# TensorE adds the causal mask in every search for the row maxima; query and key parts stored by dimension, stacks loaded in runs

## What was changed

In the searches of all sixteen groups, a product at the diagonal is followed by a second one, of the identity with a 128 x 128 bf16 mask, that accumulates into its last 128 columns, and VectorE reduces these tiles with the plain maximum. With it come further edits: query and key parts are stored with the dimension ahead of the head, so that a stack is loaded by 6 transfers in place of 12, while a block's unit is stored by two in place of one and the biases of queries and keys are loaded by eight in place of two; ScalarE evicts the query and key projections of blocks 2 to 5 in place of VectorE; the chain of the moments on GpSimd is planned in three parts; the projections of later blocks are placed elsewhere; and the cost model, and with it the order on every engine, is altered.

```diff
--- before.py
+++ after.py
@@ -29,6 +29,8 @@
 VW = 32
 PARTS = 3
 TERMS = [(0, 0), (0, 1), (0, 2), (1, 0), (1, 1), (2, 0)]
+
+RUNS = [(0, 3), (3, 2), (5, 1)]
 KS = len(TERMS) * HD
 KM = KS + PARTS
 PSLOTS = 4
...
@@ -198,8 +203,12 @@
     PLAN.add("pool", place, ns, ns + 60, task, needs, None, frees)
 
 
-def on_sp(place, dma_ns, task, needs=()):
-    PLAN.add("sp", place, 70, dma_ns, task, needs)
+def on_sp(place, dma_ns, task, needs=(), issues=1):
+    PLAN.add("sp", place, ISSUE_NS * issues, dma_ns, task, needs)
+
+
+
+ACT_EVICTS = (2, 3, 4, 5)
 
 
 def plan_projection(n, places):
@@ -219,7 +228,10 @@
         for i in range(CC):
             on_pe(place + 0.3 * i, 870, ("qk", n, u, i), [("copy_xT", n, i)], ("qk", n, u) if i == 0 else None)
         needs = [("qk", n, u, 1)] + ([("part2", (k - 2) // (2 * CC), UNITS[(k - 2) % (2 * CC)])] if k >= 2 else [])
-        on_dve(place - 1, 560, ("evict_qk", n, u), needs, ("qk", n, u))
+        if n in ACT_EVICTS:
+            on_act(place - 1, CH, ("evict_qk", n, u), needs, ("qk", n, u), 1)
+        else:
+            on_dve(place - 1, 560, ("evict_qk", n, u), needs, ("qk", n, u))
         needs = [("evict_qk", n, u)] + ([("store_parts", n - 1, u)] if n else [])
         on_act(place + 1.5, CH, ("part0", n, u), needs)
         if n < 2:
@@ -228,7 +240,7 @@
             on_pool(place + 1.5, 1160, ("rest", n, u), [("part0", n, u)])
         on_act(place + 2.5, CH, ("part1", n, u), [("rest", n, u)])
         on_pool(place + 3, 1160, ("part2", n, u), [("part1", n, u)])
-        on_sp(place + (4 if n >= NC else 1), 1920, ("store_parts", n, u), [("part2", n, u)])
+        on_sp(place + (4 if n >= NC else 1), 1920, ("store_parts", n, u), [("part2", n, u)], 2)
     for w in range(2):
         place = p["v", w]
         for t in range(2):
...
@@ -267,12 +280,14 @@
                ([("store", prev)] if prev is not None else []), ("z", m, w))
         for t in (2 * w, 2 * w + 1):
             on_dve(a["bn1"] + 0.3 * t, 335, ("bn1", m, t), [("add_z", m, w)])
-            on_act(a["xn"] + 0.5 * t, C, ("xn", m, t), [("mom1", m)], None, 2)
+            on_act(a["xn"] + 0.5 * t, C, ("xn", m, t), [("mom1", m, 2)], None, 2)
             on_act(a["scaled"] + 0.5 * t, C, ("scaled", m, t), [("inv", m), ("xn", m, t)], None, 2)
             on_dve(a["bn2"] + 0.3 * t, 335, ("bn2", m, t), [("z2", m, w)])
-            on_act(a["out"] + 0.5 * t, C, ("out", m, t), [("mom2", m)], None, 2)
+            on_act(a["out"] + 0.5 * t, C, ("out", m, t), [("mom2", m, 2)], None, 2)
         on_pool(a["xnb"] + w, 1190, ("xnb", m, w), [("xn", m, 3)])
-    on_pool(a["mom1"], 3600, ("mom1", m), [("bn1", m, t) for t in range(TPC)])
+    for part in range(3):
+        on_pool(a["mom1"], 1200, ("mom1", m, part), [("bn1", m, t) for t in range(TPC)] + (
+            [("mom1", m, part - 1)] if part else []))
     on_dve(a["amax"], 1200, ("amax", m), [("xn", m, t) for t in range(TPC)])
     on_pool(a["scale"] - 1, 250, ("scale", m), [("amax", m)])
     on_dve(a["inv"] - 1, 300, ("inv", m), [("scale", m)])
...
@@ -295,7 +312,7 @@
     on_act(place - 2, CH, ("copy_w", m), [("w", m)], ("w", m))
 for n in range(NC, BLOCKS):
     b, j = n // NC - 1, n % NC
-    plan_projection(n, [NSTEP * G * b + 1 + (8 * j + k) * 3.7 for k in range(8)])
+    plan_projection(n, [NSTEP * G * b + 14 + (8 * j + k) * 4.15 for k in range(8)])
 
 
 for m in range(BLOCKS - NC):
@@ -305,6 +322,8 @@
 
 
 LATE = 18
+
+ADDED_MASK = tuple(range(GROUPS))
 work = np.cumsum([150 + (CH if kc < c else (i + 1) * P) for c, h, i, kc in MAXT])
 base = np.cumsum([0] + [width(s % NSTEP)[1] + 60 for s in range(2 * NSTEP)])
 for g in range(GROUPS):
@@ -314,8 +333,10 @@
     for t, (c, h, i, kc) in enumerate(MAXT):
         cols = CH if kc < c else (i + 1) * P
         needs = [("stacks", g, c)] if t == 0 or MAXT[t - 1][0] != c else []
-        on_pe(places[t], cols * 0.4167 + 3, ("sc", g, t), needs, ("sc", g, t))
-        on_dve(places[t], cols * 1.043 + 65, ("take", g, t), [("sc", g, t)], ("sc", g, t))
+        diagonal = kc == c
+        on_pe(places[t], cols * 0.4167 + 3 + 56 * (diagonal and g in ADDED_MASK), ("sc", g, t), needs, ("sc", g, t))
+        on_dve(places[t], cols * 1.043 + (150 if diagonal and g not in ADDED_MASK else 65), ("take", g, t),
+               [("sc", g, t)], ("sc", g, t))
         if t in MAX_END:
             k = NC * g + c
             on_dve(places[t], 150, ("collect", g, c), [("take", g, t)] + (
@@ -336,7 +357,7 @@
         if g >= 2:
             needs.append(("exp", g - 2, K_LAST[c], HG - 1))
         place = (-30, -24, -18, -11)[c] if g == 0 else 4 + 4 * c if g == 1 else NSTEP * (g - 2) + K_LAST[c] + 1
-        on_sp(place, 3900, ("stacks", g, c), needs)
+        on_sp(place, 2900, ("stacks", g, c), needs, 2 * len(RUNS))
         needs = [("store_v", NC * (g // G) + c, w) for w in range(2)]
         if g >= 2:
             needs.append(("pv", g - 2, NSTEP - 1))
@@ -377,7 +400,7 @@
 
 def transformer_layer(nc, x, Wq, bq, Wk, bk, Wv, bv, Wo, bo, wq8_words, wscale, fbias, out):
 
-    qk_parts = [nc.dram_tensor(f"{n}_parts", [B * C, NC, PARTS, CH], BF16).ap() for n in "qk"]
+    qk_parts = [nc.dram_tensor(f"{n}_parts", [GROUPS, NC, PARTS, HD, HG, CH], BF16).ap() for n in "qk"]
     v_scratch = nc.dram_tensor("v_scratch", [N, H * VW], F32).ap()
     max_scratch = nc.dram_tensor("max_scratch", [GROUPS * NC, PARTS, HG * CH], BF16).ap()
     y_scratch = nc.dram_tensor("y_scratch", [B * H, VW, T], F32).ap()
...
@@ -550,8 +581,10 @@
 
             def store_parts(n, u):
                 sp.wait_ge(part2_ready, count(n, u))
-                sp.dma_start(qk_parts[u // CC][n // NC * C + (u % CC) * P:n // NC * C + (u % CC + 1) * P, n % NC],
-                             parts[:, u]).then_inc(parts_stored[u], 16)
+                for half in range(2):
+                    g = n // NC * G + 2 * (u % CC) + half
+                    sp.dma_start(qk_parts[u // CC][g, n % NC].rearrange("s d h t -> (d h) s t"),
+                                 parts[half * HG * HD:(half + 1) * HG * HD, u]).then_inc(parts_stored[u], 16)
 
             def store_v(n, w):
                 wait_taken(sp, "v", n, w)
@@ -563,14 +596,15 @@
             def load_stacks(g, c):
                 if g % (G // 2) == 0:
                     for u in (g % G // 2, CC + g % G // 2):
-                        sp.wait_ge(parts_stored[u], 16 * (NC * (g // G) + c + 1))
+                        sp.wait_ge(parts_stored[u], 32 * (NC * (g // G) + c + 1))
                 if g >= 2:
                     sp.wait_ge(exps_done, STILES * (g - 2) + HG * (K_LAST[c] + 1))
-                for term, pair in enumerate(TERMS):
-                    for stack, scratch, part in zip((q_stack, k_stack), qk_parts, pair):
-                        rows = scratch[g * HG * HD:(g + 1) * HG * HD, c, part].rearrange("(h d) t -> d h t", d=HD)
-                        sp.dma_start(stack[term * HD:(term + 1) * HD, g % 2, c], rows
-                                     ).then_inc(stack_loaded[g % 2][c], 16)
+                for first, terms in RUNS:
+                    rows = slice(first * HD, (first + terms) * HD)
+                    q_rows = qk_parts[0][g, c, TERMS[first][0]].unsqueeze(0).broadcast_to([terms, HD, HG, CH])
+                    sp.dma_start(q_stack[rows, g % 2, c], q_rows).then_inc(stack_loaded[g % 2][c], 16)
+                    sp.dma_start(k_stack[rows, g % 2, c], qk_parts[1][g, c, 0:terms].rearrange("s d h t -> (s d) h t")
+                                 ).then_inc(stack_loaded[g % 2][c], 16)
 
             def load_v(g, c):
                 b, part = g // G, g % G
@@ -640,8 +674,10 @@
             load_x(1)
             with nc.allow_non_contiguous_dma("per-partition biases, 256 words each"):
                 for m, b_ in enumerate((bq, bk)):
-                    sp.dma_start(bqk[:, m * CC:(m + 1) * CC],
-                                 b_.rearrange("(o p) -> p o", p=P)).then_inc(biases_loaded, 16)
+                    for k in range(G):
+                        sp.dma_start(bqk[k % 2 * HG * HD:(k % 2 + 1) * HG * HD, m * CC + k // 2],
+                                     b_[k * HG * HD:(k + 1) * HG * HD].rearrange("(h d) -> d h", h=HG)
+                                     ).then_inc(biases_loaded, 16)
             for dst, b_ in ((bv_all, bv), (bo_all, bo), (fscale_all, wscale), (fbias_all, fbias)):
                 sp.dma_start(dst[:], b_.partition_broadcast(P)).then_inc(biases_loaded, 16)
 
...
@@ -656,15 +692,17 @@
 
         @block.gpsimd
         def _(pool):
-            for tile, value in ((ident, 0.0), (ident16, 0.0), (causal, 0.0)):
+            for tile, value in ((ident, 0.0), (ident16, 0.0), (causal, 0.0), (causal16, 0.0)):
                 nc.gpsimd.memset(tile[:], value).then_inc(const_fill, 1)
-            pool.wait_ge(const_fill, 3)
+            pool.wait_ge(const_fill, 4)
             for tile in (ident, ident16):
```

(103 more changed lines are left out.)

## The program it belongs to

```python
q = heads(x @ Wq.T + bq); k = heads(x @ Wk.T + bk); v = heads(x @ Wv.T + bv)
att = einsum('bhqd,bhkd->bhqk', q, k) / sqrt(256)
att = softmax(where(tril(ones(T, T)), att, -inf))
y = einsum('bhqk,bhkd->bhqd', att, v)          # B, T, C, H = 4, 2048, 256, 16
x = layernorm(x + y @ Wo.T + bo)
x_q, x_scale = quantise_rows(x)                # amax / 127, round, clip
x = layernorm(x + (x_q @ weight_q.T) * x_scale * weight_scale + bias)
```

## Where the time went without the edit

| | |
|---|---|
| time, median of 3 (lowest, highest) | 1886.75 us (1885.84, 1887.5) |
| profiled execution: own time, span | 1889.7 us, 1887.9 us |
| TensorE matmul busy | 1774.8 us, 94% |
| VectorE busy | 1601.9 us, 85% |
| ScalarE busy | 1398.3 us, 74% |
| GpSimd busy | 637.3 us, 34% |
| TensorE clock granted, mean | 0.97 |

### Profiler output for the unedited kernel

The page is one execution under the profiler, slowest core; times in us unless marked ns, Lnnn a source line. Parts: engine busy times, 40 slices in busy tenths (PEclk is TensorE's granted clock), DMA queues, the critical chain, the costliest instruction groups (busy, mean ns, idle before and its releaser), DMA issues. The chain is left out here.

```text
span 1887.9 us, 72246 instructions
## 1 busy us (share of the span) xinstructions
PE 1774.8 (94%) x29972; PEld 862.4 (46%) x29972; DVE 1601.9 (85%) x4124; ACT 1398.3 (74%) x2997; POOL 637.3 (34%) x1237
## 2 busy tenths in 40 slices
PE   7899999999899999999989999999989999999961
PEld 3334445555344444445444444445534454445421
DVE  4799888889899898889889898989989999999532
ACT  4347877777778788777777787877778777888861
POOL 5412213122335343331334262522232333311454
PEclk9989999999999999999999999999999999999975
DMA  7661413333243342415143351513233251401120
GB/s 228 184 138 63 132 57 89 98 90 101 62 111 113 86 137 70 148 59 122 40 105 101 106 153 41 131 68 98 84 87 86 62 114 39 130 15 38 44 86 29
DMA packets 168310, 176.72 MB, mean 94 GB/s; under 512 B 26992, under 2 KB 135024, under 8 KB 167984
## 3 DMA queue, kind: packets, MB, share of 16 engines
q1 hardware_dynamic: 166888, 171.42, 32.1%
q10 hardware_dynamic: 1096, 0.69, 0.1%
HBM read 103.61 MB, written 68.42 MB: 91 GB/s over the span
## 5 line engine op out<-in xcount | busy, mean ns | idle before, releaser
L950 ACT ACTIVATE probs<-banks 128x512 f32<-128x512 f32 (+3 forms) x2560 | 1194.6, 543 | 345.0 <-PE banks L796 338.2
L1021 DVE TENSOR_REDUCE max_part<-banks 128x1 f32<-128x512 f32 x1536 | 1001.6, 683 | 70.0 <-PE banks L796 64.2
L796 PE MATMUL banks<-q_stack,k_stack 99*32 99x512 bf16 (+3 forms) x10240 | 883.1, 350 | 12.2 <-ACT probs L950 7.0
L796 PE MATMUL banks<-k_stack,q_stack 96*32 96x512 bf16 (+3 forms) x10240 | 880.2, 352 | 9.8 <-DVE max_part L1021 3.6
L904 PE MATMUL banks<-probs,v_group 128*32 128x512 f32 (+3 forms) x5120 | 591.9, 532 | 26.8 <-POOL probs L690 26.1
L1024 DVE CUSTOM_DVE_ANT_0 masked_tile<-banks,causal 128x128 f32<-128x128 f32 (+3 forms) x1024 | 480.8, 483 | 44.3 <-PE banks L796 39.1
L796 PEld LDWEIGHTS banks<-q_stack,k_stack 99*32 99x32 bf16 x10240 | 298.7, 96 | 386.5 <-ACT probs L950 196.3
L796 PEld LDWEIGHTS banks<-k_stack,q_stack 96*32 96x32 bf16 x10240 | 301.7, 97 | 346.1 <-issue 131.9
L690 POOL TENSOR_SCALAR_AFFINE_SELECT probs<-probs 128x512 f32<-128x512 f32 x256 | 162.9, 638 | 723.3 <-ACT probs L950 692.4
L904 PEld LDWEIGHTS banks<-probs,v_group 128*32 128x32 f32 x5120 | 157.3, 110 | 107.8 <-POOL probs L690 38.8
L796 PE MATMUL banks<-xT,wT 128*32 128x512 f32 x1024 | 135.3, 618 | 0.4 <-ACT xT L962 0.4
(11 more groups left out here) (90 smaller groups left out, 829.8 us busy)
## 6 DMA issues: line engine op xcount, KB each, us to landing
q_stack<-q_parts SPq DMA_DIRECT2D x384, 64.0 KB, 3.0
k_stack<-k_parts SPq DMA_DIRECT2D x384, 64.0 KB, 3.1
v_scratch<-v_pad SPq DMA_DIRECT2D x32, 512.0 KB, 3.6
v_group<-v_scratch SPq DMA_DIRECT2D x64, 256.0 KB, 4.5
y_scratch<-o_sb SPq DMA_DIRECT2D x64, 256.0 KB, 4.3
q_parts<-parts SPq DMA_DIRECT2D x32, 384.0 KB, 3.0
k_parts<-parts SPq DMA_DIRECT2D x32, 384.0 KB, 3.5
x_in<-in_L_attn_x SPq DMA_DIRECT2D x18, 512.0 KB, 4.7
```

What stands on the lines that cost most here:

```text
L796: last = nc.tensor.matmul(out[lo:hi], left[:, lo:hi], right, **flags)
L950: nc.scalar.activation(probs[:, s % PSLOTS, h, 0:w], st_ps[t % PS_RING][:, 0:w], ACT.Exp, scale=SCALE).then_inc(exps_done, 1)
L1021: last = nc.vector.reduce_max(slot, ps, AX_X)
```

## Forecast, written ahead of the run

The prediction took TensorE to bound the long middle and VectorE to be fuller only late. From 1887 us it added 23 for the first twelve groups, took off 5 for the last four and 8 at the front: 1897 us, between 1864 and 1925.

## On the chip

Run time went up by 2.3%.

The kernel became slower: 1931.45 us (median; 1928.73 to 1932.05) against 1887.12 us, a ratio of 1.023 (95% interval 1.0212 to 1.0248), +44 us where +10 had been forecast, and outside the range. The span of the profiled execution grew from 1887.9 to 1930.1 us.

What follows compares the result with a forecast made beforehand.

Steps and rivals of the forecast that it cites:

- TensorE bounds the middle, and a mask product costs 0.06 us: Long middle: TensorE busy 247.9 of 250 us; 1,024 added products of 128 columns at 0.06 us make 61 us.
- About half of the columns' 61 us is absorbed in gaps of TensorE's stream: First twelve groups: gaps in TensorE's stream absorb half of the added products' time, leaving about +23 us.
- VectorE is rid of 84 us of accumulator reads and 12 us of evictions, and TensorE's waits shrink by it: VectorE loses 1,024 accumulator reads (84 us) and 16 evictions (12 us); TensorE's waits for banks VectorE has not taken shrink.
- In the last four groups VectorE is the fuller engine and its relief outweighs the product, -5 us: Last four groups: VectorE's 5 us less a group outweighs TensorE's added 3.8 us, for about -5 us.
- The front gains 8 us by fewer and longer loads of stacks and by evictions on ScalarE: Front, transfers busy 0.74 of the first 50 us: fewer, longer stack loads and evictions on ScalarE give some 8 us.

## Review

### Why the prediction missed: the direction held, the other edits cost where a gain was forecast

**The main cause.** The 44 us have two parts of about the same size. Moving the mask to TensorE costs 22 us in the changed order (1931.45 us, against 1909.12 us with VectorE's fused instruction back and nothing else changed), and 31 us by itself in the order of before (1919.83 against 1888.58 us). The remaining 20 us come from the other edits, for which the prediction had -8 us. Most of that is put down to two places in GpSimd's order, in groups 6 and 10 of the sixteen: it waits there for a load of a residual block with the diagonal mask of the next product behind it. Putting these two sums later, with nothing else changed, gave 1914.66 us, 17 us less, and 15 us of it lie in these two groups. That was measured with the added products in place. With VectorE's instruction back the same two stalls are there (GpSimd waits 8.24 and 9.01 us, TensorE idles 4.95 and 5.72 us), but the sums were not moved in that kernel, so that they make up as much of its 20 us is argued.

**TensorE bounds the middle, and a mask product costs 0.06 us.** This held. In the changed kernel the mask product starts 0.06 us ahead of the next product, and TensorE is busy for 249.4 of 250 us between 250 and 500 us. The direction of the forecast rested on this.

**About half of the columns' 61 us is absorbed in gaps of TensorE's stream.** The size was near: taking the products out of the changed kernel with the order kept gave 1904.55 us, so 27 of 61 us had shown, and making them twice cost 40 us more (1971.74 us). The share that shows is not fixed; it was 0.44 for the first product and 0.66 for the second. The Trainium skill says in "Perfetto Trace Analysis", Identifying the Most-Contended Engine, that matmul busy time is no good measure of how close TensorE is to its roofline. The trace agrees: busy time stood at 94% before, after, and after with the products taken out, while 27 of 61 us showed.

**VectorE is rid of 84 us of accumulator reads and 12 us of evictions, and TensorE's waits shrink by it.** This step failed. The accumulator reads lay under the next instruction: read and next maximum start at the same time, and a full VectorE starts the next tile 606 ns after a masked one and 598 ns after a plain one. Its busy time fell by 12.6 us, of which 11.9 us are the evictions that ScalarE took; with the mask alone moved it fell by 1.2 us. In the changed order the plain maximum is worth 4.6 us over the fused instruction (1904.55 against 1909.12 us, both without the product). TensorE's weight loads did wait less for VectorE's maxima (81.6 against 102.3 us in these two runs), but little of that was time of the kernel. What absorbed the products were waits for VectorE and ScalarE that the products themselves filled, and not VectorE's relief; that half was near the truth is luck in this part.

**In the last four groups VectorE is the fuller engine and its relief outweighs the product, -5 us.** The sum came out (-4 us) by luck, the reason did not. The stretch that was cited for it, 1500 to 1700 us before the change, has VectorE busy for 189.4 of 200 us but TensorE for 196.8. Groups 12 to 14 became 6.2 us longer; the last group with the close became 10.4 us shorter, and equally so (152.9 us) without the products, so that comes with the other edits.

**The front gains 8 us by fewer and longer loads of stacks and by evictions on ScalarE.** This term failed, and it was all that the forecast had for the other edits, which together cost 20 us in this order. Group 0 with the front went from 217.2 to 219.2 us, and the transfers' share of the first 50 us from 0.74 to 0.77. TensorE waits there once for 5.24 us, until 94.65 us, for the row maxima of the second pass to be loaded, and waits of that kind came to 2.6 us in the whole kernel before; in the order planned without the added products that wait is absent and group 0 took 211.1 us, so part of the gain was there to be had. Here lies most of the miss: 28 us, from -8 to +20, of 34. The forecast read the edits by the work they save, and did not ask what the new order on GpSimd puts ahead of a mask that TensorE waits for. In group 6 the load landed so late that GpSimd waited 8.44 us; TensorE then idled 5.08 us, and its clock fell behind the stall (0.66 of full on average in each of the next two stretches of 5 us; 1.00 in the same stretches once the sums were put later). That stall and its like in group 10 took 15 us off those groups when they were removed (230.4 to 215.3 us).

**What the rest of the edits is worth.** With the two stalls' 17 us taken off, the other edits leave the time about where it was (1909 - 17 = 1892 us, an estimate that carries the 17 us over from the kernel with the products, against 1888.6). In an order planned without the added products they took 1896.92 us. The close is 10 us shorter. Groups 3, 7 and 11 took 341.4 us after the change without the products, against 321.2 us before; they hold projections now that other groups held before, and how much of the 20 us is work moved and how much is time lost was not separated.

**What stays open.** Two things make the load of the residual late for its mask, and they were not tried apart. The load stands behind two stacks whose 12 transfers were issued within 8.5 us, where 24 took 13.8 us before, and it was used 12.9 us after its issue instead of 4.1. And the pieces of a projection that lay between the first steps of group 6 before are elsewhere now, so that the mask is due sooner. That the sums' place ahead of the mask turns this into lost time is shown; what makes the load late is argued. Why the mask costs 31 us in the order of before and 22 us in the changed one was not asked either.

### What to carry to other kernels

Before a short instruction is credited with its busy time, look whether the next one on its engine starts under it: being rid of 84 us of accumulator reads was worth 5 us. Where engines run in a fixed order, ask of every instruction that waits for a transfer what stands behind it; a sum that was not needed before the next group cost some 15 us at two places, because a mask on TensorE's path stood behind it. Moving work onto the engine that bounds the kernel costs only the part that does not fall into its gaps, and here that part grew with the work: 26 ns a tile for the first product (27 us over 1,024 tiles), 39 ns for the second.

### What the runs showed of the hardware

VectorE's instruction that masks a tile and takes its maximum in one costs hardly more than the plain maximum of the same size: 606 against 598 ns from start to start at 512 columns, its separate read of the accumulator included. A stall of TensorE of 5 us cost more than its length: behind it the clock granted was 0.66 of full on average over two stretches of 5 us, between the levels of 1.2 GHz (0.5) and 2.4 GHz (1.0), and with two such stalls (5.08 and 5.04 us) removed their groups became 15 us shorter.
